# An audio tower of token pooling, attention and experts on one core: the first and last six stages in orders of their own

**Trace summary.** How to read it: one execution, slowest core, us unless ns; L and a number is a source line. 1 busy time by engine, 2 the same in 40 slices (tenths; PEclk the granted TensorE clock), 3 DMA queues, 4 the chain that set the end, 5 groups by cost and what they waited for, 6 DMA issues and landing times.

```text
span 630.5 us, 9993 instructions
## 1 busy us (share of the span) xinstructions
PE 518.5 (82%) x2530; PEld 296.0 (47%) x2530; DVE 518.8 (82%) x1609; ACT 352.9 (56%) x712; POOL 282.9 (45%) x474
## 2 busy tenths in 40 slices
PE   0034878999899998999989989999899989896497
PEld 0003334555655455545644565555554655543253
DVE  5336399999999999999999999999999966648752
ACT  0307256866767676766676667666676575322032
POOL 0002384555555456445555555545544554521131
PEclk9996789999999999999999999999999989997599
DMA  7997387757796668666875678666966910200000
GB/s 249 404 348 202 130 266 186 220 170 204 209 267 209 193 189 275 218 208 164 259 248 193 183 226 261 211 185 193 281 216 204 257 43 10 77 8 14 7 1 1
DMA packets 40066, 116.48 MB, mean 185 GB/s; under 512 B 16992, under 2 KB 23600, under 8 KB 36528
## 3 DMA queue, kind: packets, MB, share of 16 engines
q1 hardware_dynamic: 40048, 116.27, 61.0%
HBM read 112.84 MB, written 3.09 MB: 184 GB/s over the span
## 4 chain that ended last, share of the span: by engine, by line
DVE 37%; PE 16%; issue 13%; POOL 11%; DMA 10%; ACT 8%; SPq 4%; DVEq 1%; ACTq 0%; POOLq 0%
DVE product L990 15%; DMA xx<-in_x 5%; POOL offset L442 5%; DVE bn L1026 5%; DMA xt<-in_x 4%; POOL rstd L438 2%; PE psum L925 2%; DVE kb L1054 2%; ACT L636 2%; DVE late L1090 2%; PE psum L749 2%; PE psum L789 2%; DVE mv L1031 2%; DMA xx<-in_zeros 2%; DVE h L1047 1%
## 5 line engine op out<-in xcount | busy, mean ns | idle before, releaser
L990 DVE CUSTOM_DVE_ANT_0 product<-xt,psum,wproj_b 128x256 f32<-128x256 f32 x384 | 161.7, 479 | 13.6 <-DMA xt<-in_x 11.2
L789 PE MATMUL psum<-mats,aT 128*128 128x512 f32 x288 | 139.4, 608 | 7.3 <-ACT aT L621 7.3
L565 ACT ACTIVATE xx<-xx 128x4096 f32<-128x4096 f32 x24 | 86.9, 3619 | 58.6 <-DMA xx<-in_x 54.0
L749 PE MATMUL psum<-xx,spread 128*32 128x512 f32 x768 | 90.0, 610 | 33.9 <-POOL spread L454 33.9
L789 PEld LDWEIGHTS psum<-mats,aT 128*128 128x128 f32 x288 | 51.1, 189 | 71.3 <-issue 61.1
L772 PE MATMUL psum<-mats,stats 128*128 128x256 f32 x288 | 70.6, 398 | 5.9 <-ACT stats L590 5.9
L749 PEld LDWEIGHTS psum<-xx,spread 128*32 128x32 f32 x768 | 22.9, 112 | 96.9 <-issue 61.5
L772 PEld LDWEIGHTS psum<-mats,stats 128*128 128x128 f32 x288 | 57.3, 200 | 15.9 <-ACT stats L590 7.2
L435 POOL TENSOR_TENSOR neg_mean<-mv,const 128x1 f32<-128x1 f32 x48 | 11.3, 235 | 115.1 <-DVE mv L1031 115.1
L442 POOL TENSOR_TENSOR offset<-neg_mean,rstd 128x1 f32<-128x1 f32 x48 | 55.8, 1162 | 6.9
L438 POOL TENSOR_TENSOR rstd<-ve,const 128x1 f32<-128x1 f32 x96 | 53.1, 553 | 7.5
(11 more groups left out here) (157 smaller groups left out, 1007.3 us busy)
## 6 DMA issues: line engine op xcount, KB each, us to landing
xx<-in_x SPq DMA_DIRECT2D x92, 512.0 KB, 9.1
xt<-in_x SPq DMA_DIRECT2D x22, 2048.0 KB, 8.1
pos<-in_L_tok_pos_emb SPq DMA_DIRECT2D x24, 128.0 KB, 8.0
tower_out<-h SPq DMA_DIRECT2D x23, 128.0 KB, 2.2
mats<-in_mats SPq DMA_DIRECT2D x1, 2828.0 KB, 28.1
xt<-in_x SPq DMA_DIRECT2D x4, 512.0 KB, 6.8
xt<-in_experts SPq DMA_DIRECT2D x1, 2048.0 KB, 14.2
weight<-expo SPq DMA_DIRECT2D x96, 2.0 KB, 6.2
```

The costliest lines, as they stand in the source:

```text
L565: act.activation(xx[p][:, 1, :], xx[p][:, 0, :], ACT.Square).then_inc(S["squared"], 1)
L749: last = pe.matmul(bank[0][s * BL:(s + 1) * BL, :], spread[:, s, j, :], xx[p][:, :, col:col + D], start=(j == 0), stop=(j == JR - 1), tile ...
L789: last = pe.matmul(to, aT[:, c, :], w[:, c, :], start=(c == 0), stop=(c == 1))
L990: last = dve.tensor_tensor_reduce(out=product[:, j, :], in0=xt[p][:, c * D:(c + 1) * D], in1=wproj_p[:, 0:D], scale=1.0, scalar=wproj_b[:, ...
```

**Old kernel.**

| what | value |
|---|---|
| median of 3 runs | 633.22 us (630.43 to 636.24) |
| the profiled execution's own time | 632.35 us |
| its span on the core | 630.5 us |
| PE / DVE busy | 518.5 us (82%) / 518.8 us (82%) |
| ACT / POOL busy | 352.9 us (56%) / 282.9 us (45%) |
| DMA | 116.48 MB, mean 185 GB/s |

**Reference program.**

```python
def _L0_tok_ref(...):
    w = jax.nn.softmax(blocks @ w_proj_w + b, axis=-1)      # over the 16 rows of a block
    wmean = sum(w * blocks); wstd = sqrt(sum(w * (blocks - wmean)**2) + 1e-8); bmax = blocks.max(axis=2)
    out = layernorm(concat([wmean, wstd, bmax]) @ s_proj_w + s_proj_b) * ln_g + ln_b + pos_emb
def _L0_attn_ref(...):                                      # on layernorm(h), added to h
    q, k, v = x @ Wq + bq, x @ Wk + bk, x @ Wv + bv
    def step(state, qkv):                                   # token after token, for each clip
        attn = softmax(q_t . k_t * scale over heads)
        return decay * state + (1.0 - decay) * attn * v_t
    out = layernorm((q * states + sigmoid(q * aug)) @ Wo + bo) * ln_scale + ln_bias
def _L0_ffn_ref(...):                                       # on layernorm(h), added to h
    scores = softmax(xf @ w_gate.T); best 2 of 8 experts in the best 2 of 4 groups for each token
    routed_in = xf[flat_idx] * weights                      # flat_idx: expert numbers, so rows 0 to 7 of xf
    routed_out = silu(grouped_mm(routed_in, w1, counts)) * grouped_mm(routed_in, w3, counts), then grouped_mm(., w2, counts)
    shared = silu(xf @ sw1.T) * (xf @ sw3.T) @ sw2.T
    out = shared.at[flat_idx].add(routed_out)
```

**Change tried.** The six periods before the loop and the six after it are replaced, on each engine, by a written-out list of the same operations in an order of its own. In the first, the token rows of tile 1 and the weight matrices are loaded ahead of the block rows of tile 0, and the projection row comes by one load on ScalarE's queue. The mean shift of the attention weights is formed by TensorE with a matrix of -1/D and one row matmul for the bias, and VectorE adds it to the weights from PSUM; before, VectorE made a row of it and GpSimd added that row. In the last six, tiles 0 to 17 (instead of 0 to 21) are routed first, in pieces set among the other operations, and the four table matmul groups are spread, each with an evacuation of its own. The counts of the two batches are added by two matmuls into one PSUM tile. The last tile's gated product and its output come after the segment bounds. The loop and the routed tiles are as before.

```diff
+            load_first_rows()
+            load_token_rows(at_tile(1))
+            load_late_rows()
+            load_mats()
+            place_weights(at_tile(0))
+            load_wide()
+            load_block_rows(at_tile(0))
+            load_token_rows(at_tile(2))
+            load_rows()
+            load_block_rows(at_tile(1))
+            load_sproj()
+            place_weights(at_tile(1))
+            load_pos(at_tile(0))
...
-            sp.dma_start(const[:], a["const"]).then_inc(early_in, 16)
-            sp.dma_start(wproj[:], a["L0_tok_w_proj_w"].rearrange("d a -> a d").broadcast_to([P, D])).then_inc(early_in, 16)
-            sp.dma_start(wproj_b[:], a["L0_tok_w_proj_b"].rearrange("(a n) -> a n", a=1).broadcast_to([P, 1])).then_inc(early_in, 16)
-            load_first_rows()
-            load_block_rows(tile_of(0, 0))
-            sp.dma_start(mats[:, 0:n_sproj], a["mats"][:, 0:n_sproj]).then_inc(stats_in, 16)
-            sp.dma_start(rows[:], a["rows"].broadcast_to([P, sum(ROWVECS)])).then_inc(stats_in, 16)
-            load_token_rows(tile_of(0, 1))
-            sp.dma_start(late[:], a["late_rows"].broadcast_to([P, sum(LATE_ROWS)])).then_inc(mats_in, 16)
-            sp.dma_start(mats[:, n_sproj:], a["mats"][:, n_sproj:]).then_inc(mats_in, 16)
-            load_pos(tile_of(0, 0))
-            place_weights(tile_of(0, 0))
-            load_block_rows(tile_of(0, 1))
-            for k in range(2, LAGS):
...
-            def shift_weights():
-
-                pool.wait_ge(setup_pool, SETUP_POOL)
-                for n, (w, row) in enumerate(((wq, bq), (wk, bk), (wv, bv))):
-                    pool.wait_ge(shifts, n + 1)
-                    pool.tensor_tensor(w, w, row.rearrange("p (a n) -> p a n", a=1).broadcast_to([P, 2, CH]), ALU.add).then_inc(shifted_w, 1)
-
...
-            def setup():
-
-                pe.wait_ge(mats_in, 32)
-                pe.wait_ge(setup_act, 2)
-                pe.wait_ge(setup_pool, SETUP_POOL)
-                for n, (w, sums_of) in enumerate(((wq, qvu), (wk, kq_p), (wv, ffn_p))):
-                    for c in range(2):
-                        last = pe.matmul(sums_of[:, :], ones, w[:, c, :], start=(c == 0), stop=(c == 1))
-                    last.then_inc(column_sums, 1)
...
+            def shift_of(w, row, to):
+
+                for c in range(2):
+                    pe.matmul(to[:, :], mean_block, w[:, c, :], start=(c == 0), stop=False)
+                return pe.matmul(to[:, :], mean_row, row, start=False, stop=True)
+
+            def shift_query():
+                pe.wait_ge(mats_in, 16)
+                pe.wait_ge(late_in, 16)
+                shift_of(wq, bq_row, qvu).then_inc(shift_q, 1)
+
+            def shift_key():
+                pe.wait_ge(scaled, 1)
+                shift_of(wk, bk_row, kq_p).then_inc(shift_k, 1)
+
+            def shift_value():
+                pe.wait_ge(wv_kept, 1)
+                pe.wait_ge(bv_kept, 1)
+                shift_of(wv, bv_row, ffn_p).then_inc(shift_v, 1)
+
...
+            pe.wait_ge(const_in, 16)
+            transpose_maxima(at_tile(0))
+            shift_query()
+            spread_keep()
+            mark_token()
+            shift_key()
+            shift_value()
+            weighted_sums(at_tile(0))
+            transpose_maxima(at_tile(1))
+            transpose_stats(at_tile(0))
+            shift_out()
+            project_stats(at_tile(0))
+            weighted_sums(at_tile(1))
+            transpose_a(at_tile(0))
+            transpose_stats(at_tile(1))
+            query(at_tile(0))
+            transpose_maxima(at_tile(2))
+            key(at_tile(0))
+            project_stats(at_tile(1))
...
+            def keep_wv():
+
+                dve.wait_ge(mats_in, 16)
+                dve.wait_ge(keep_spread, 1)
+                dve.tensor_tensor(wv, wv, ffn_p.rearrange("p (a n) -> p a n", a=1).broadcast_to([P, 2, CH]), ALU.mult).then_inc(wv_kept, 1)
+
+            def shifted(w, by):
+
+                return dve.tensor_tensor(w, w, by.rearrange("p (a n) -> p a n", a=1).broadcast_to([P, 2, CH]), ALU.add)
+
+            def shifted_query():
+                dve.wait_ge(shift_q, 1)
+                shifted(wq, qvu).then_inc(wq_ready, 1)
+
...
+            dots(at_tile(0), 0)
+            dots(at_tile(0), 1)
+            dots(at_tile(0), 2)
+            dots(at_tile(0), 3)
+            maxima8(at_tile(0))
+            logit_max(at_tile(0))
+            maxima1(at_tile(0))
+            dots(at_tile(1), 0)
+            invert_sum(at_tile(0))
+            dots(at_tile(1), 1)
+            dots(at_tile(1), 2)
+            maxima8(at_tile(1))
+            dots(at_tile(1), 3)
+            logit_max(at_tile(1))
+            keep_wv()
+            shifted_query()
+            shifted_key()
+            maxima1(at_tile(1))
+            shifted_value()
+            maxima8(at_tile(2))
+            variance(at_tile(0))
+            dots(at_tile(2), 0)
+            dots(at_tile(2), 1)
+            dots(at_tile(2), 2)
+            maxima1(at_tile(2))
+            invert_sum(at_tile(1))
...
+            def route_shift(batch, lo, hi):
+
+                done(dve, "gated", at_tile(hi - 1))
+                if batch == 0:
+                    done(dve, "summed", at_tile(TILES - 2))
                 link(dve.tensor_reduce(t1[:, lo:hi], gate[:, lo:hi, :], AX.X, ALU.max))
                 link(dve.tensor_tensor(sc[:, lo:hi, :], gate[:, lo:hi, :], cols(t1[:, lo:hi], E), ALU.subtract))
                 assert steps[0] == GATE_SHIFTED[batch], steps
+
...
+            def count_early():
+                link(dve.tensor_reduce(mine[:], chosen[:, 0:2 * EARLY, :].rearrange("p n e -> p e n"), AX.X, ALU.add))
+                assert steps[0] == COUNT_EARLY, steps
+
+            def count_late():
+
+                link(dve.tensor_scalar(chosen[:, 2 * TILES - 2:2 * TILES, :], chosen[:, 2 * TILES - 2:2 * TILES, :],
+                                       const[:, C_EVEN:C_EVEN + 1], None, ALU.mult))
+                link(dve.tensor_reduce(mine_late[:], chosen[:, 2 * EARLY:, :].rearrange("p n e -> p e n"), AX.X, ALU.add))
+                assert steps[0] == COUNT_READY, steps
+
...
+            route_shift(0, 0, EARLY)
+            variance(at_tile(22))
+            odd_state(at_tile(20))
+            dots(at_tile(23), 3)
+            query_state(at_tile(20))
+            logit_max(at_tile(23))
+            silu_a(at_tile(19))
...
+            residual_stats(at_tile(21))
+            token_scale(at_tile(23))
+            head_sum(at_tile(22))
+            norm_mean(3, at_tile(21))
+            token_out(at_tile(23))
+            weigh_value(at_tile(22))
+            norm_mean(1, at_tile(23))
+            result(at_tile(20))
+            even_state(at_tile(22))
...
+            count_early()
+            silu_a(at_tile(22))
+            silu_b(at_tile(22))
+            attention_out(at_tile(23))
+            attention_mean(at_tile(23))
+            residual(at_tile(23))
...
+            route_shift(1, EARLY, TILES)
+            silu_a(at_tile(23))
+            route_scores(1, EARLY, TILES)
+            route_groups(EARLY, TILES)
+            route_ranks(EARLY, TILES)
+            route_expert(0, EARLY, TILES)
+            route_expert(1, EARLY, TILES)
+            count_late()
             route_weights(EARLY, TILES)
-            dve.wait_ge(counted, 1)
-            link(dve.tensor_copy(count[:], bank[3][:, 0:E]))
-
-            link(dve.tensor_tensor_scan(seg_end[:], ones[:, 0:E], count[:], 0.0, ALU.mult, ALU.add))
-            link(dve.tensor_tensor(seg_start[:], seg_end[:], count[:], ALU.subtract))
+            silu_b(at_tile(23))
+            result(at_tile(23))
             weigh_pairs(tile_of(0, 0))
             routed_tiles(dve, routed)
...
+            def count_chosen():
+
+                pe.wait_ge(tab_rowed[2], 1)
+                pe.wait_ge(route, COUNT_EARLY)
+                pe.matmul(bank[3][:, 0:E], ones, mine[:], start=True, stop=False)
+                pe.wait_ge(route, COUNT_READY)
+                pe.matmul(bank[3][:, 0:E], ones, mine_late[:], start=False, stop=True).then_inc(counted, 1)
...
-SETUP_POOL = 5
-TABLE_BANKS = (0, 1, 3, 5)
+TABLE_BANKS = (0, 1, 3, 1)
 TABLE_READY = 6
-EARLY = TILES - 2
-GATE_SHIFTED, COUNT_READY, ROUTE_DONE = (2, 28), 52, 59
+EARLY = 18
+GATE_SHIFTED, COUNT_EARLY, COUNT_READY, ROUTE_DONE = (2, 29), 27, 53, 60
```

More of the change, by code:

```diff
@@ new lines, in _ @@
+            load_block_rows(at_tile(3))
+            place_weights(at_tile(3))
+            load_pos(at_tile(2))
+            load_block_rows(at_tile(4))
+            load_pos(at_tile(3))
+            load_token_rows(at_tile(5))
+            load_block_rows(at_tile(5))
+            load_pos(at_tile(4))
+            place_weights(at_tile(4))
+            with sp.Fori(LAGS // 2, TILES // 2 - 1) as h:
+                for c in range(2):
+                    at = lambda lag: tile_of(h, c - lag)
+                    store(at(6))
```

(263 more changed lines are left out.)

704 lines of the change are left out of this document (399 added, 305 removed).

**Effect.** The edit saved 4.7% of the run time.

The kernel takes 603.21 us (602.21 to 604.78), against 633.36 us for the kernel before in the same comparison; the ratio is 0.9526 (95% interval 0.9477 to 0.9576). The span of the profiled execution fell from 630.5 to 600.2 us.

The account below looks back on a forecast made before the run. The prediction took VectorE's idle time ahead of the loop and TensorE's 83.6 busy of 104 us after it as the limits, leaving the loop untouched: 633 - 20 - 11 = 602 us, range 589 to 617.

Parts of the forecast that it names:

- a gain of 20 us ahead of the loop: Ahead of the loop: with the new lists the loop should start near 102 us, a gain of 20 us.
- 11 us behind it: Between loop and routed tiles: last gate about 10 us sooner, what follows 1 or 2 us; counted as 11 us.
- The sum for the front: VectorE ahead of the loop: 90 us for first rows, old work and shifts, plus 12 us of stalls, near 102 us.
- 9 us for the first rows: Start of the front: VectorE needs about 9 us for the first rows.
- 12 us for all other stalls: Ahead of the loop: TensorE's half clock, first weighted sums waiting for the value shift, and other stalls cost 12 us.
- VectorE's idle time is what can be won there: Ahead of the loop: VectorE is busy 75.7 of 122 us; its 46 us idle lies nearly all before 80 us.
- the column sums of the weights: Ahead of the loop: TensorE forms them only at 64.67, after GpSimd, with the second tile's weighted sums behind them.
- GpSimd's additions: Weight setup ahead of the loop: the new lists drop these; VectorE does the shifts, some 5 us.
- the rows could be scored in that idle time: Ahead of the loop: rows of tiles 1 and 2 could be scored in VectorE's idle time before 80 us.
- The last tile's gate: After the loop: with early routing in gaps and tables spread, it comes about 10 us sooner than 577.97.
- The routing in the gaps: After the loop: the early batch's routing, 568.21 to 582.45 on VectorE, moves into gaps.
- The strongest way to the other side: In-order lists stall at one another's waits: loop starts at 120 us, end near 640 us; chance of slower 0.03.

**Why the prediction was right, and which of its reasons were not.**

The forecast was 602 us, a gain of 20 us ahead of the loop and 11 us behind it; measured were 603.21 us, and in the traces 22.6 and 8.5. That the sum is so near is in part luck: the two halves missed by about 2.5 us in opposite directions.

**The main cause.** VectorE's idle time ahead of the loop fell from 46.3 to 21.6 us with its work nearly unchanged, and the loop began at 98.9 instead of 121.5 us. VectorE waited 1.4 us for rows instead of 11.2, and 3.6 us at the first tiles' variances instead of 25.0; 7.4 us of waiting for the weight shifts are new. It goes on from tile 0's scores to tile 1's at 18.9 us instead of 28.0. Two placements are necessary for this, each shown by undoing it in the new kernel: with tile 1's rows loaded behind tile 0's block rows the kernel took 617.85 us, and with ScalarE's exponential of tile 0's scores behind the squares (and the placing of the weights that it forms behind the block rows on the load queue) 618.69 us, with the loop at 114.0 and 115.0 us. Each loses 15 to 16 of the 22.6 us. How much of this is due to the new lists putting the value weights behind tile 1's scores was not taken apart. TensorE's granted clock ahead of the loop differed as well, 0.98 in the new kernel, 0.92 before, 0.88 and 0.86 in these two runs; but VectorE's long waits there, 17.6 and 16.8 us, ended with a load and with ScalarE's exponential, not with TensorE.

**What is only argued** is the shorter wait at the variances, the larger of the two that went: in the two runs just named it stayed at 5.6 and 4.4 us, but VectorE also came to it later there, so they do not show what made it. By the traces 13.2 of the 25 us were tile 0's, whose mean square stood on ScalarE behind tile 1's squares, and these behind a load until 46.45 us; in the new list it stands ahead of them. The other 11.2 us were tile 1's, at the weighted sums behind the weight setup. No run undoes ScalarE's order of mean square and squares, or VectorE's order, alone.

**The sum for the front was right in its total.** It put VectorE's work ahead of the loop at 81 us and its idle time at 9 us for the first rows and 12 us for all other stalls, so 102; measured were 77.2, 6.2 and 15.4 us, together 98.9. The work and the first rows came out lower and the other stalls higher, so the misses partly cancel. That VectorE's idle time is what can be won there was the step that carried the forecast.

**The reasons given with it were partly wrong.** The prediction named the column sums of the weights standing ahead of tile 1's weighted sums, and GpSimd's additions. With the shifts put back ahead of tile 1's sums the kernel took 606.3 us and the loop began 2.7 us later, although the sums themselves moved by 9 us. With GpSimd adding the shifts again it took 600.6 us, no slower than the 603.21 of the new kernel. And the kernel before, with only the setup moved early, took 628.75 us: part of the gain, as the weights then delay the rows of tile 1.

**What it did not see** is the exponential. The old lists with both the setup and tile 1's rows early took 633.42 us, no gain at all: the rows were in, but VectorE waited until 39.6 us for ScalarE to free the one buffer of scores, behind the weight setup and squares that themselves waited for a load. The prediction said the rows could be scored in that idle time; that needs ScalarE's new order as well as the early load.

**Behind the loop the mechanism held and a term was too large.** The last tile's gate was forecast about 10 us sooner and came 7.7 us sooner (78.9 us after the loop, before 86.6); what follows was to gain 1 or 2 us and gained 0.9. TensorE was idle for 86.6 - 76.1 = 10.5 us of the stretch up to that gate before and 78.9 - 72.9 = 6.1 us after, so 4.5 us of it were closed, while its busy time there shrank by 3.2 us (its granted clock read 0.97 before and 1.00 after). The routing in the gaps was the right reason: with the early batch in one block the kernel took 610.31 us, and from the loop's start to the end 6.7 us more. What the spread tables give alone was not tried.

The strongest way to the other side that was named, lists that stall at one another's waits, did occur, but in the old lists with two placements moved, not in the new ones.

**What to carry to other kernels.**

When every engine runs its own list, look at the front for the engine with the most work and ask, wait by wait, what its next piece needs: a load, and also a buffer that another engine frees. Here, bringing only the load forward in the old lists (with the weight setup) gave nothing, 633.42 us, and in the new lists undoing either the early load or the early release of the buffer cost some 15 us. An operation that looks like the bottleneck because it stands ahead of a visible wait may be cheap to leave there, if the loaded engine has other work meanwhile: 9 us later sums cost 2.7 us here.

**What the runs showed that was not expected.**

After the loop the new order lets VectorE and GpSimd meet in places where both slow down. VectorE's maximum of 128x2048 takes 2.28 us as a rule, and GpSimd's addition of 128x256 0.73 us; once in the new kernel, VectorE's took

```profile
491.06 3.17 DVE L1304 TENSOR_TENSOR max<-xt 128x2048 f32<-128x2048 f32 x1
```

and GpSimd's, behind an operation of its usual length,

```profile
490.82 1.27 POOL L524 TENSOR_TENSOR late<-late 128x512 f32<-128x512 f32 x1 [3.30 <-DVE late L1395]
492.05 2.78 POOL L529 TENSOR_TENSOR h1b<-h,rows 128x256 f32<-128x256 f32 x1
```

The Trainium skill, GPSIMD Engine Reference, Specifications, says that GpSimd's SBUF interfaces are shared with VectorE, with contention when VectorE has two SBUF inputs. The trace agrees: both operations have two SBUF inputs, and 0.9 and 2.0 us were lost one after the other.

The kernel before has such meetings too, ahead of the loop, where GpSimd added the shifts to the weights; this maximum takes 1.22 us as a rule:

```profile
63.30 2.30 DVE L1003 TENSOR_TENSOR max<-max 128x1024 f32<-128x1024 f32 x1
```

TensorE's first shift matmuls were slow: a group of four took 3.62 us at 24.7 us in the new kernel, again 3.62 at 33.0, and 1.98 us for the like group at 37.9, while the granted clock of 24 to 33 us and of 33 to 46 us reads 1.00. Why the two disagree stays open.
